# Attention rounds of an eight-core transformer layer, each engine's steps taken in another order

## The diff under test

Each engine's loop over the rounds is put in another order, and the counts on `dsm` follow. TensorE goes scores(r+1), values(r), weights_t(r), averages(r-1) in place of averages(r). ScalarE evicts averages a round later. VectorE goes part1(r+1), evictions(r-2), part2(r), where it had part1(r), part2(r), evictions(r-1). No operation, size or buffer changes. The diff, cut to the order and the waits:

```diff
@@ -422,6 +422,14 @@
             def qkv_view(tq):
                 return xs[1 + tq % 2][:, 0:12288].rearrange("p (k n) -> p k n", k=48)
 
+            def d_sub(r):
+
+                return 6 * r - 2 if r else 2
+
+            def d_part2(r):
+
+                return 6 * r + 4 if r + 1 < NR else 6 * r + 2
+
             def attn_tensor(t, p):
                 def scores(r):
                     tq = r // 4
@@ -430,7 +438,7 @@
                         t.wait_ge(aq[tq % 2], 16 * (tq // 2 + 1))
                     if r >= 2:
 
-                        t.wait_ge(dsm, 6 * (r - 2) + 2)
+                        t.wait_ge(dsm, d_sub(r - 2))
                     for k in range(4):
                         for g in range(4):
                             for i in range(4):
@@ -441,11 +449,7 @@
                                     x[:, 0:32, o], x[:, 32:40, o], start=True, stop=True)
                     m.then_inc(asc, 1)
 
-                t.wait_ge(aev, p.nev)
-                scores(0)
-                for r in range(NR):
-                    if r + 1 < NR:
-                        scores(r + 1)
+                def values(r):
                     if r >= 1:
                         t.wait_ge(aevv, r)
                     t.wait_ge(avc, r + 1)
@@ -454,13 +458,17 @@
                         m = t.transpose(bank[2][:, :].bitcast(F16)[:, 128 * k:128 * k + 128],
                                         w[:, 128 * k:128 * k + 128], ident[:, :])
                     m.then_inc(avt, 1)
-                    t.wait_ge(dsm, 6 * r + 6)
+
+                def weights_t(r):
+                    t.wait_ge(dsm, d_part2(r) + 4)
                     if r >= 1:
                         t.wait_ge(aevp, r)
                     for k in range(4):
                         m = t.transpose(bank[3][:, :].bitcast(F16)[:, 128 * k:128 * k + 128],
                                         pn[r % 2][:, 128 * k:128 * k + 128], ident[:, :])
                     m.then_inc(apt, 1)
+
+                def averages(r):
                     t.wait_ge(aevv, r + 1)
                     t.wait_ge(aevp, r + 1)
                     if r >= 1:
@@ -474,6 +482,17 @@
                                          start=True, stop=True)
                             if k == 3:
                                 m.then_inc(aav, 1)
+
+                t.wait_ge(aev, p.nev)
+                scores(0)
+                for r in range(NR + 1):
+                    if r + 1 < NR:
+                        scores(r + 1)
+                    if r < NR:
+                        values(r)
+                        weights_t(r)
+                    if r >= 1:
+                        averages(r - 1)
                 t.wait_ge(aevo, 2 * NR)
                 t.wait_ge(dev, 2 * NR)
 
@@ -505,10 +524,17 @@
 
             def attn_scalar(a, p):
                 def exps(r):
-                    a.wait_ge(dsm, 6 * r + 2)
+                    a.wait_ge(dsm, d_sub(r))
                     if r >= 2:
-                        a.wait_ge(dsm, 6 * (r - 2) + 5)
+                        a.wait_ge(dsm, d_part2(r - 2) + 3)
                     a.activation(ex[r % 2], sc[r % 2], AF.Exp, scale=ISD).then_inc(aex, 1)
+
+                def outs(r):
+                    for g in (0, 2):
+                        a.wait_ge(aav, 4 * r + g + 1)
+                        if r % 4 == 0 and r >= 8:
+                            a.wait_ge(aost[(r // 4) % 2], 32)
+                        a.activation(out_view(r, g), av_view(g), AF.Copy).then_inc(aevo, 1)
 
                 a.wait_ge(mm, p.nmm)
                 exps(0)
@@ -523,11 +549,9 @@
                     a.wait_ge(apt, r + 1)
                     a.activation(pT[r % 2], bank[3][:, :].bitcast(F16)[:, 0:512], AF.Copy
                                  ).then_inc(aevp, 1)
-                    for g in (0, 2):
-                        a.wait_ge(aav, 4 * r + g + 1)
-                        if r % 4 == 0 and r >= 8:
-                            a.wait_ge(aost[(r // 4) % 2], 32)
-                        a.activation(out_view(r, g), av_view(g), AF.Copy).then_inc(aevo, 1)
+                    if r >= 1:
+                        outs(r - 1)
+                outs(NR - 1)
 
             def attn_vector(v, p):
                 def bc(x):
@@ -537,7 +561,7 @@
                     v.wait_ge(asc, r + 1)
                     b3 = bank[r % 2][:, 0:128].rearrange("p (g k) -> p g k", g=16)
                     s3 = sc[r % 2].rearrange("p (g k) -> p g k", g=16)
-                    n = 6 * r
+                    n = d_sub(r) - 2
                     v.tensor_reduce(mx[r % 2], b3, AX.X, ALU.max).then_inc(dsm, 1)
                     v.wait_ge(dsm, n + 1)
                     if r >= 2:
@@ -546,15 +570,15 @@
 
                 def part2(r):
                     v.wait_ge(aex, r + 1)
-                    n = 6 * r
+                    n = d_part2(r)
                     e3 = ex[r % 2].rearrange("p (g k) -> p g k", g=16)
                     v.tensor_reduce(sm[r % 2], e3, AX.X, ALU.add).then_inc(dsm, 1)
-                    v.wait_ge(dsm, n + 3)
+                    v.wait_ge(dsm, n + 1)
                     v.reciprocal(ri[r % 2], sm[r % 2]).then_inc(dsm, 1)
-                    v.wait_ge(dsm, n + 4)
+                    v.wait_ge(dsm, n + 2)
                     v.tensor_mul(pm[r % 2].rearrange("p (g k) -> p g k", g=16), e3,
                                  bc(ri[r % 2])).then_inc(dsm, 1)
-                    v.wait_ge(dsm, n + 5)
+                    v.wait_ge(dsm, n + 3)
                     if r >= 2:
                         v.wait_ge(apt, r - 1)
 
@@ -566,11 +590,14 @@
 
                 v.wait_ge(mm, p.nmm)
                 v.wait_ge(cload2, 64)
+                part1(0)
                 for r in range(NR):
-                    part1(r)
+                    if r + 1 < NR:
+                        part1(r + 1)
+                    if r >= 2:
+                        evs(v, r - 2)
                     part2(r)
-                    if r >= 1:
-                        evs(v, r - 1)
+                evs(v, NR - 2)
                 evs(v, NR - 1)
 
             def evs(v, r):
```

## What the kernel has to compute

```python
q = (hidden_states @ Wq).reshape(B, S, H, D)        # H = 32, D = 128
k = (hidden_states @ Wk).reshape(B, S, KV, D)       # KV = 8
v = (hidden_states @ Wv).reshape(B, S, KV, D)
...
k = jnp.repeat(k, H // KV, axis=2)
v = jnp.repeat(v, H // KV, axis=2)
scores = jnp.einsum('bshd,bstd->bsht', q, k) / scale
attn = jax.nn.softmax(scores, axis=-1)
out = jnp.einsum('bsht,bstd->bshd', attn, v).reshape(B, S, HS)
return out @ Wo
```

## Where the time went without the edit

| | |
|---|---|
| median of 3 runs | 4067.82 us (4052.22 to 4075.66) |
| profiled execution, its own time | 4077.33 us |
| profiled execution, span of the slowest core (7) | 4075.3 us |
| spans of the other cores | 4029.4 to 4075.2 us |
| busy: PE, DVE, ACT, POOL | 80%, 61%, 35%, 5% of the span |
| first scores of attention start at | 2143.61 us |
| last evictions of attention (L581) | 2241.73 us, 1.29 us long |
| third load of q, k, v: issued, on the chain for | 2172.19 us, 18.10 us |
| fourth load: issued, on the chain for | 2199.92 us, 17.94 us |
| TensorE's idle time before the first scores of third and fourth load | 5.54 and 6.86 us |
| chain after attention: store `xn_wo<-xs`, load `xs<-xn_wo` | 8.68 us, 26.39 us |

### Profiler output for the unedited kernel

How to read it: one execution, slowest core, us unless ns; L and a number is a source line. 1 busy time by engine, 2 the same in 40 slices (tenths; PEclk the granted TensorE clock), 3 DMA queues, 4 the chain that set the end, 5 groups by cost and what they waited for, 6 DMA issues and landing times.

```text
span 4075.3 us, 70695 instructions; the slowest of 8 cores (4029.4 to 4075.3 us)
## 1 busy us (share of the span) xinstructions
PE 3269.5 (80%) x25184; PEld 2389.2 (59%) x25184; DVE 2497.8 (61%) x2981; ACT 1419.5 (35%) x3171; POOL 206.9 (5%) x424
## 2 busy tenths in 40 slices
PE   4499998893997728999765499782899999958987
PEld 1366666772665616676664266561666667845766
DVE  2765566775565666666555556566555557756667
ACT  3133333551433412333323133341333334522333
POOL 0000000000000000000001000000000000000000
PEclk8799999996999969999885699996999999979999
DMA  8377777894888995777995588898355558975798
GB/s 136 93 151 154 159 148 184 207 210 143 188 179 230 229 212 122 159 165 182 212 216 165 150 189 181 227 242 192 88 118 126 117 120 226 219 200 135 173 238 259
DMA packets 215573, 717.76 MB, mean 176 GB/s; under 512 B 18880, under 2 KB 76224, under 8 KB 160192
## 3 DMA queue, kind: packets, MB, share of 16 engines
q0 software_dynamic: 51264, 381.80, 49.2%
q1 hardware_dynamic: 163968, 331.45, 24.4%
HBM read 816.04 MB, written 182.45 MB: 245 GB/s over the span
## 4 chain that ended last, share of the span: by engine, by line
PE 59%; DMA 20%; DVE 9%; issue 5%; ACT 4%; SPq 1%; another core or an unknown queue 0%; DVEq 0%; ACTq 0%; POOL 0%; POOLq 0%
PE bk L806 37%; PE bk L901 21%; DMA x<-xs 3%; DMA xs<-x 2%; ACT fin L1084 1%; DMA xs<-qd 1%; DMA zb<-u_w3A 1%; DMA xs<-xn_w3C 1%; DMA xs<-xin 1%; DMA zb<-p_qkv 1%; ACT fin L1082 1%; DMA zb<-u_qkv 1%; DMA out<-xs 1%; DVE raw L1159 1%; DMA xs<-xn_wo 1%
## 5 line engine op out<-in xcount | busy, mean ns | idle before, releaser
L901 PE MATMUL bk<-xs,raw 128*128 128x512 f16 x4352 | 975.4, 383 | 142.9 <-DVE xs L1245 67.6
L901 PEld LDWEIGHTS bk<-xs,raw 128*128 128x128 f16 x4352 | 428.8, 99 | 640.3 <-issue 163.8
L806 PE MATMUL bk<-xs,raw 128*128 128x256 f16 x4896 | 627.3, 280 | 147.9 <-DVE wla L1114 74.2
L806 PE MATMUL bk<-xs,wlb 128*128 128x256 f16 x5440 | 662.2, 274 | 47.3 <-ACT e1b L1047 47.2
L806 PE MATMUL bk<-xs,wla 128*128 128x256 f16 x5440 | 659.9, 274 | 48.4 <-ACT e1a L1047 48.2
L806 PE MATMUL bk<-xs,wsum 128*128 128x256 f16 x3264 | 419.4, 280 | 295.7 <-DVE xs L1218 156.9
L806 PEld LDWEIGHTS bk<-xs,raw 128*128 128x128 f16 x4896 | 488.6, 100 | 222.7 <-issue 154.9
L806 PEld LDWEIGHTS bk<-xs,wlb 128*128 128x128 f16 x5440 | 532.0, 99 | 136.8 <-issue 65.1
L806 PEld LDWEIGHTS bk<-xs,wla 128*128 128x128 f16 x5440 | 529.8, 98 | 138.1 <-issue 68.0
L806 PEld LDWEIGHTS bk<-xs,wsum 128*128 128x128 f16 x3264 | 326.5, 100 | 372.5 <-issue 300.0
L1139 DVE TENSOR_TENSOR wsum<-raw 128x4096 f16<-128x4096 f16 x44 | 100.8, 2291 | 236.5 <-PE bk L806 236.5
(11 more groups left out here) (127 smaller groups left out, 3510.3 us busy)
## 6 DMA issues: line engine op xcount, KB each, us to landing
raw<-w POOLq DMA_DIRECT2D x168, 1024.0 KB, 10.7
raw<-s_w12A POOLq DMA_DIRECT2D x48, 1024.0 KB, 7.3
raw<-wqkv POOLq DMA_DIRECT2D x48, 1024.0 KB, 11.4
raw<-wo POOLq DMA_DIRECT2D x32, 1024.0 KB, 11.4
raw<-s_w3A POOLq DMA_DIRECT2D x24, 1024.0 KB, 9.3
s_w12A<-raw SPq DMA_DIRECT2D x16, 1024.0 KB, 8.3
x<-fin SPq DMA_DIRECT2D x32, 512.0 KB, 6.4
x<-xs SPq DMA_DIRECT2D x32, 512.0 KB, 8.0
```

Source lines behind the costliest of these rows:

```text
L806: r = t.matmul(ps, wt[:, woff + 128 * c:woff + 128 * c + 128], mv[:, c], start=(first and c == 0), stop=(c == 7), skip_group_check=not first)
L901: r = t.matmul(ps, W[:, o:o + 128], xb[:, kk, c], start=(kk == 0 and c == 0), stop=(kk == 1 and c == 7))
```

## On the chip

New time over old: 1.0097, so slower.

The changed kernel takes 4114.47 us (median of its runs) where the kernel before, run beside it, takes 4069.55 us. The ratio is 1.0097, with a 95% interval from 1.0072 to 1.0122: 39.5 us slower, 29 to 50 us by the interval (each times 4069.55). It isn't the quotient of the two medians, since it leaves out the runs in which one die had a lower granted clock.

The account below looks back on a forecast made before the run. It took TensorE's order to bound a round before (5.10 us) and a ring through VectorE and TensorE after (7.3 us, 2.2 more); with slipped loads, attention ends 37 us later, unabsorbed, giving 4104 us, range 4084 to 4120.

Parts of the forecast that it names:

- The bound of a round: Loop over rounds before the change: bound by TensorE's order, 5.10 us, with 1.70 us idle ahead of the averages, which goes.
- The sum of the ring: One round after the change, from scores through VectorE's work to transposes and averages: 7.3 us, 2.2 more than before.
- Scores until maximum: First part of a round after the change: TensorE's scores until VectorE's maximum starts, 2.02 us.
- The gaps: Idle time between the steps of one round after the change, some 0.2 us in all.
- The loads: Third load in attention issued at about 2185 us, landing near 2204; fourth landing near 2243; attention ending near 2280.
- TensorE's two waits ahead of these loads: Idle stretches of TensorE before the third and fourth load, 5.5 and 6.9 us: not shrinking, as the loads slip too.
- The end: Whole kernel: attention ends 37 us later, nothing absorbs it, 4104 us; chance of slower by over 0.5%: 0.83.
- The way to the other side: VectorE not waiting behind scores: rounds about 4.1 us, 1 us less in each of 16, about 4050 us; chance 0.03.

## Afterwards

### Why the prediction was right, and the step that missed

**The main cause.** VectorE's `part1` (maximum and subtraction) of the next round was put ahead of `part2` (normalising and spreading the weights) of the present one, while TensorE still makes the next scores ahead of the transposes that need part2. So each round became one ring: scores, maximum and subtraction, evictions, part2, transposes, averages. A round takes 7.2 us instead of 5.1, and the rounds of attention together 114.1 us instead of 84.9. Undoing that one order alone, with averages and evictions left a round later, brought a round to 4.6 us, attention from 131.1 back to 101.0 and, in a second profile, 100.5 us, and the kernel to 1.0006 of the time before (0.9976 to 1.0036). Doing it alone in the kernel before made a round 7.05 us, attention 121.0 us instead of 97.0 and the ratio 1.0076 (1.0046 to 1.0107).

**The bound of a round.** The prediction said that TensorE's order bound the round, with 1.70 us of idle time ahead of the averages, and that the change would remove that. It did, but for 1.5 us once in the last round. The idle time came back as a wait of 3.60 us one step sooner, ahead of the weights' transposes, for VectorE.

**The sum of the ring.** Predicted were 7.3 us; a round in mid-attention took 7.22, the ones beside it 7.31 and 7.08. Scores until maximum were set at 2.02 us and took 2.13, maximum and subtraction 0.75 and 0.67, evictions 1.45 and 1.20, part2 1.90 and 1.89, transposes 0.45 (an estimate, as none of the rows shown has them) and 0.54, averages 0.54 and 0.54. The gaps, set at 0.2, were 0.25, all at the hand-over from VectorE to TensorE. So the evictions were the term that was mis-sized most: before the change the pair took 1.29 to 1.76 us, 1.45 in the round that was read, and after it 1.28 or 1.29 in every round (both on the slowest core), and part2 began 0.08 us before they ended. Why they had been longer is not shown. With the evictions put ahead of the maxima, rounds fell to 5.7 to 6.3 us and together by 15.7 us, so that term is shown by itself, at about 1 us a round. The Trainium skill, Perfetto Trace Analysis, "Summary: the profiler window per engine type", says that a VectorE instruction's window ends before its semaphore has spread; the trace agrees, as the transposes start 0.25 us after the end of the multiply that they wait for.

**The loads.** The prediction had the third load leave at about 2185 us, the fourth land near 2243 and attention end near 2280. On the slowest core these were 2185.34, 2242.4 and 2279.4. It said that TensorE's two waits ahead of these loads wouldn't shrink, as the loads slip too. They didn't shrink; they grew, from 12.1 to 17.0 us (mean of the cores). Longer rounds should have hidden more of a load of 16 to 18 us, and where only the maxima were moved, and the evictions not, they did: 9.4 us of waits were left. Evictions a round later cost that again, since the load stands behind the store of the evicted averages. With the loads of the changed kernel issued ahead of these stores the waits were gone, those 12.1 us too that the kernel before had, and attention took 114.0 us. So the late loads are a real cost, but the smaller part of what the change added: 4.9 of 34.1 us, against 29.2 in the rounds.

**The end.** Predicted were 37 us more and 4104 us; measured were 39.5 (29 to 50) and 4114.47. Attention accounts for 34.1 on the mean core. The prediction's 37 compared two slowest cores, and the profiles have 36.4 for these (99.4 and 135.8); a mean would have been the better basis. Of the 36.4, 28.1 lie in the rounds and 8.3 in the waits for the loads; the prediction gave no such split, only the times of the loads, which came true. The rest isn't explained by a run here and lies inside the interval.

**The way to the other side.** The kernel was to take about 4050 us if VectorE's work didn't wait behind the scores, with a round at VectorE's own 4.1 us, 1 us less in each of 16 rounds. The changed kernel with the maxima put behind part2 is that kernel, and it took 1.0006 of the time before (0.9976 to 1.0036). This step of the prediction missed in two places. Its rounds took 4.6 to 5.0 us and together gained 8.0 us, half of the 16; in the round read, VectorE still waited 0.84 us for the averages ahead of its evictions. And the waits for the two loads, which the prediction left out here, grew from 12.1 to 24.1 us. For the third load (means of the cores) the scores that need it were due about 6 us sooner, after 33.8 instead of 39.6 us from the first scores, while the load left 2.0 us later (29.6 instead of 27.6 us), as its store waits for evictions that come a round later. No run tried shorter rounds and sooner loads together.

### What to carry to other kernels

When two engines each work a step ahead for the other, write down the order of both and follow one full round from wait to wait: the sum of what stands on that ring is the period, whatever each engine's busy share says. Here a single swap cost 2 us a round (7.05 instead of 5.10 us when made alone), as "a round sooner" on VectorE used up the slack that "a round ahead" on TensorE had made. Neither engine was full: in attention VectorE was busy for 59% of the time before the change and 38% after it, TensorE for 55% and 41%, and the shares over the whole span, 61% and 80%, did not move. Look as well at what a late step releases: the stores behind the evictions, and the loads behind the stores in the same queue, moved with them.

### What the runs showed of the hardware

The same 3 MB load of q, k and v took 11.8 and 12.1 us (third and fourth load, mean of the cores) from issue to first use when it left 3.7 and 3.8 us ahead of the 2 MB store of a group of rounds (slowest core), and 16.6 and 16.1 us when it left right behind it. Load and store were both issued by SyncE. The first load of attention in the kernel before, with no store of averages near it and the second load issued right behind it, took 11.8 us (10.3 to 14.1). So a load right behind a store took 4 to 5 us longer than one with a transfer behind it; no run had the load with no transfer near it. The Trainium skill, DMA: Bandwidth & Descriptors, "Issuing engines are not separate DMA queues", says that DMAs of all issuing engines run on the same 16 DMA engines and interleave. No run here issued the load and the store from two engines, so that these durations neither bear this out nor speak against it.

TensorE's transposes started 0.25 us after the end of the VectorE multiply that they waited for, in the changed kernel and with the maxima put behind part2.
